# Layer 1 cut into row chunks of 4, 8, 8, 6 and 6 tiles instead of 4, 8, 8, 8 and 4, in a two-layer graph attention kernel

### What does this kernel compute?

```python
# layer 0
scores = (x @ W @ a1)[:, None] + (E @ W @ a2)[None, :]
e = where(adj > 0, leaky(scores, 0.2), -9e15)
x = layernorm(x + elu(softmax(e, axis=1) @ E + x))
# layer 1
wh = x @ W1
e = where(adj > 0, leaky((wh @ a_src)[:, None] + (wh @ a_dst)[None, :], 0.01), -1e9)
x = layernorm(x + softmax(e, axis=1) @ wh + bias)
```

### What does the change do?

Both tuples belong to (layer 0, layer 1). Layer 0 stays as it is. In layer 1 the fourth chunk goes from 8 to 6 row tiles and the fifth from 4 to 6; the third chunk's seeded steps go from 20 to 16 and the fourth's from 10 to 18. The last chunk has no seeded step, before and after.

```diff
-WIDTHS = ((4, 8, 8, 8, 4), (4, 8, 8, 8, 4))
-SEEDS = ((29, 28, 28, 26, 24), (27, 20, 20, 10, 0))
+WIDTHS = ((4, 8, 8, 8, 4), (4, 8, 8, 6, 6))
+SEEDS = ((29, 28, 28, 26, 24), (27, 20, 16, 18, 0))
```

### What did one profiled run look like?

How to read it: one execution, slowest core, us unless ns; L and a number is a source line. 1 busy time by engine, 2 the same in 40 slices (tenths; PEclk the granted TensorE clock), 3 DMA queues, 4 the chain that set the end, 5 groups by cost and what they waited for, 6 DMA issues and landing times.

```text
span 632.5 us, 14283 instructions
## 1 busy us (share of the span) xinstructions
PE 503.1 (80%) x6039; PEld 234.2 (37%) x6039; DVE 558.5 (88%) x764; ACT 540.3 (85%) x626; POOL 161.4 (26%) x105
## 2 busy tenths in 40 slices
PE   1307667989989799999988977588888888899994
PEld 0204344434443334433445533243333333333352
DVE  4899999999799998989768897969988998889795
ACT  0869995999999997899989989578997999779883
POOL 1080100366026650277001001006101430121050
PEclk9999998989999999999999989689999999999997
DMA  8998985866667746550100100000000000000000
GB/s 196 406 362 297 348 317 194 278 237 220 227 207 268 260 141 235 191 168 2 35 20 1 37 2 2 28 8 2 10 8 28 1 18 16 4 1 18 1 19 10
DMA packets 18252, 76.16 MB, mean 120 GB/s; under 512 B 6300, under 2 KB 8524, under 8 KB 9996
## 3 DMA queue, kind: packets, MB, share of 16 engines
q1 hardware_dynamic: 17384, 74.89, 33.9%
q0 software_dynamic: 112, 0.28, 0.2%
q10 hardware_dynamic: 692, 0.08, 0.1%
HBM read 74.16 MB, written 1.09 MB: 119 GB/s over the span
## 4 chain that ended last, share of the span: by engine, by line
issue 29%; DVE 28%; PE 21%; ACT 18%; POOL 2%; DMA 1%; SPq 0%; POOLq 0%; ACTq 0%; DVEq 0%
ACT Pm L802 15%; DVE junk L932 14%; PE acc L1210 12%; PE zps L1271 6%; DVE zps L1089 5%; DVE v L909 3%; PE acc L1217 2%; ACT zps L794 2%; DMA VE<-in_L_gnn_entity_embs 1%; PE zps L1180 1%; POOL tAB L556 0%; DVE tot L996 0%; DVE tot L1001 0%; DVE Pm L841 0%; DVE s_col L1036 0%
## 5 line engine op out<-in xcount | busy, mean ns | idle before, releaser
L802 ACT ACTIVATE Pm<-zps,ebias 128x1024 f32<-128x1024 f32 (+1 forms) x320 | 291.8, 933 | 49.8 <-DVE zps L1089 44.4
L794 ACT ACTIVATE zps<-S_row,ntau_col 128x1024 f32<-128x1024 f32 (+1 forms) x210 | 200.0, 955 | 5.7
L1271 PE MATMUL zps<-D,v 128*128 128x128 bf16 x2048 | 164.3, 224 | 32.7 <-ACT zps L794 18.3
L1271 PEld LDWEIGHTS zps<-D,v 128*128 128x128 fp8e4 x2048 | 119.1, 99 | 173.2 <-ACT zps L794 82.1
L1210 PE MATMUL acc<-Pm,X 128*32 128x512 f32 (+2 forms) x1280 | 142.1, 532 | 31.0 <-ACT Pm L802 27.4
L1210 PE MATMUL acc<-Pm,VE 128*32 128x512 f32 (+2 forms) x1280 | 144.9, 525 | 24.2 <-ACT Pm L802 17.2
L932 DVE CUSTOM_DVE_ANT_0 junk<-v,adj_in 128x2048 int8<-128x2048 int8 (+3 forms) x80 | 153.9, 1951 | 3.6 <-ACT adj_in L681 3.6
L932 DVE CUSTOM_DVE_ANT_0 junk<-v,u_row 128x2048 int8<-128x2048 int8 x64 | 155.3, 2439 | 0.2
L1089 DVE SCALAR_TENSOR_TENSOR zps<-S_row,tau_col,zps 128x1024 f32<-128x1024 f32 (+1 forms) x110 | 113.4, 1052 | 40.3 <-PE zps L1271 39.6
L1217 PE MATMUL acc<-Pm,ones 128*32 128x256 f32 (+1 forms) x1280 | 86.1, 341 | 0.0
L539 POOL TENSOR_TENSOR tAB<-flag,totW 128x520 f32<-128x520 f32 (+1 forms) x7 | 9.9, 1409 | 234.4 <-issue 138.0
(11 more groups left out here) (170 smaller groups left out, 247.1 us busy)
## 6 DMA issues: line engine op xcount, KB each, us to landing
adj_in<-in_adj SPq DMA_DIRECT2D x62, 1024.0 KB, 6.2
S_row<-S_rows_scratch SPq DMA_DIRECT2D x6, 512.0 KB, 4.1
Pm<-in_adj SPq DMA_DIRECT2D x2, 1024.0 KB, 7.5
S_row<-S_rows_scratch SPq DMA_DIRECT2D x3, 256.0 KB, 3.1
out<-tAB SPq DMA_DIRECT2D x3, 256.0 KB, 2.6
adj_in<-u_row_scratch SPq DMA_DIRECT2D x2, 256.0 KB, 3.5
S_row<-S_rows_scratch POOLq DMA_DIRECT2D x1, 256.0 KB, 8.6
out<-tAB SPq DMA_DIRECT2D x2, 128.0 KB, 2.0
```

What stands on the lines that cost most here:

```text
L794: a.activation(mask_of(n), S_row[:, C % 2, 0:R(C) * P], ACT.Relu, bias=ntau_col[:, layer(C), n % JT:n % JT + 1]).then_inc(seed_done, 1)
L802: a.activation(Pm_of(k, 0, R(C) * P), mask_of(k), ACT.Exp, bias=ebias[:, layer(C), int(seeded(k)), J:J + 1])\
L1271: last = t.matmul(mask[:, r * P:(r + 1) * P], v[:, chunks[C][1] + r, J * P:(J + 1) * P], D[:, C % 2, PART * second + r, :], start=(r * P % ...
```

### How fast was the old version?

| | us |
|---|---|
| median of 3 runs | 635.17 (633.31 to 636.13) |
| the profiled execution's own time | 634.35 |
| its span in the trace | 632.5 |
| PE (TensorE matmul) busy | 503.1, 80% |
| DVE (VectorE) busy | 558.5, 88% |
| ACT (ScalarE) busy | 540.3, 85% |
| POOL (GpSimd) busy | 161.4, 26% |

### What happened to the run time?

The kernel now needs 1.3% more time.

| | before | after |
|---|---|---|
| median, us | 634.35 (4 runs) | 642.8 (641.2 to 644.61, 4 runs) |
| ratio to before | | 1.0129, 95% interval 1.0105 to 1.0153 |
| the profiled execution's own time, us | 634.35 | 641.2 |
| its span, us | 632.5 | 639.4 |
| PE, DVE, ACT, POOL busy, us | 503.1, 558.5, 540.3, 161.4 | 509.8, 560.5, 540.8, 168.7 |

The kernel is 1.3% slower. The "before" median has moved a little with one more run beside the change.

The account below looks back on a forecast made before the run. The prediction took VectorE to bound layer 1's third and fourth chunks and TensorE the fifth. Its terms, -4.5 - 6.5 + 13 + 1 = +3 us, gave 638.2 us, range 633.5 to 642.5.

Parts of the forecast that it names:

- The direction: Whole kernel: slower by over 0.5% was given 0.48, within 0.5% 0.42, faster by over 0.5% 0.1.
- Fifth chunk: Layer 1's fifth chunk: TensorE bounds it at 1.2 us a step, 38.4 us for 32, taken as 39: 13 more.
- the loss of the two-step run-ahead: Fifth chunk: three masks in flight instead of six, 3.4 us per three steps, just short of TensorE's rate, little slack left.
- Tail: Behind the fifth chunk, 9.5 us: half as much again of 4.34 us VectorE work and the final product, perhaps 1 more.
- Fourth chunk: Layer 1's fourth chunk: TensorE falls to about 39 us, VectorE sets it at about 50.5 with gaps: 6.5 us less.
- Third chunk: Layer 1's third chunk: VectorE bounds it; maxima give 9.8 us less, passes 5.1 more; 4.5 taken off, to 58.5 us.
- fastest case: Third and fourth chunks evenly loaded shrink to 56.5 and 47.5 us, fifth takes only 37.5; with the tail 633.2 us.
- the path through the three masks in flight: Fifth chunk: product, turning, VectorE and ScalarE passes plus handovers, 3.4 us per three steps, just short of TensorE's rate.

### Why was the prediction too low?

The main cause of the measured outcome is the fifth chunk of layer 1. TensorE alone fills it, before and after, and the change gives it six tiles in place of four: it grows from 25.48 to 39.89 us with TensorE busy 39.18 of them. With each product matmul in that chunk cut to half of its columns, the chunk falls by 5.8 us and the kernel from 642.8 to 637.35; with 8 of its 32 steps taken off VectorE the chunk stays at 40.2 us. The new widths without the new seed counts take 649.33 us against 634.69 before, the new seed counts without the widths 639.8.

The direction was the likeliest one of the forecast, and its main mechanism, TensorE's work moved into a chunk where nothing else hides it, is what the runs show. The step that failed is the sizing of its terms, the fifth chunk's above all: they added up to 3 us more, the spans differ by 6.9, and the time, 642.8 us, lies just above the range that ended at 642.5. All four terms erred to the same side, and two of them rest on a bound that the runs don't bear out:

- **Fifth chunk, forecast 13 us more, measured 14.4.** The forecast scaled 0.80 us for a four-tile step to 1.2 for six, 38.4 us for 32 steps, and took 39; the step takes 1.22 us and the chunk 39.89. Another 0.5 us of the miss is the chunk before, read as 26 us from a rounded window where it took 25.48. TensorE goes through rounds of turning and product: a round of eight tiles takes 1.55 us and one of six 1.22, from which an estimate is 0.16 us a tile and 0.25 us fixed. The old last chunk was narrow enough to put two steps into one round (16 rounds of eight tiles); at six tiles every step is a round of its own, 32 in all. By that estimate 64 more tiles are 10.4 us and 16 more rounds 4.0, together 14.4; scaling everything by 6/4 counted 2 us of those 4. Nor does narrowing the fourth chunk save a round there. TensorE's busy time over the three chunks, which scaling by tiles holds constant, rose from 130.0 to 133.6 us. The forecast had the loss of the two-step run-ahead in view, but priced it as latency, which had slack, and not as TensorE time.
- **Tail, forecast 1 us more, measured 2.2.** Half as much again on 4.34 us of VectorE work was called 1 us together with the product. VectorE's part is 1.2 us, and GpSimd's power (1.01 to 1.32 us), two more matmuls of the projection (0.71 to 0.94) and ScalarE's copies (0.83 to 1.04) come on top, each on the path, since almost nothing runs side by side in the tail.
- **Fourth chunk, forecast 6.5 us less with VectorE as its bound, measured 5.9.** The size was near in part by luck. With four of its twelve row maxima cut short, 7.9 us of VectorE work, the chunk takes 51.91 us against 51.94 with all of them in full at the same granted clock, 0.97, for ScalarE runs its seeds and exponentials back to back in the last third. Earlier ScalarE waits for VectorE; that the two take turns as the bound, which would make the chunk longer than either's busy time (45.1 and 43.8 us of 51.05), is read from the trace and not tried. The forecast also added 5 to 6 us of gaps "seen in the third chunk", where its rows give 63 - 58.33 = 4.7; with that the term would have been 7.6 us less and further off.
- **Third chunk, forecast 4.5 us less with VectorE as its bound, measured 3.5.** VectorE's four maxima fewer were to give 9.8 us and its four added passes to take 5.1. With the new widths and the old 20 seeds, so without the added passes, VectorE's busy time falls by 10.4 us and the chunk only from 62.48 to 59.25, ScalarE being busy 56.28 of it; with 16 seeds it takes 58.95. The saving is that of the narrower next chunk, the new seed count adds nothing, and the size was near by luck: once the maxima are gone, the third chunk no longer follows VectorE.

The forecast's fastest case has a slip in it: its own chunk times, with the tail's 1 us, come to 3.5 us less, 631.7 us and not 633.2.

The forecast also judged the path through the three masks in flight to be just short of TensorE's rate. The trace of the changed kernel agrees: the exponential of a step ends at 614.55 us, about 0.4 us before its product starts at 614.93.

Beside the 6.9 us between the two profiled spans, some executions of the changed kernel are slower at a lower mean granted clock: 641.2 and 641.4 us at 0.971, inside the forecast's range, and 644.2 and 644.6 at 0.956 and 0.959, beyond it. That puts the median over the profiled execution by 1.6 us. The fourth chunk alone took 51.05 us at a granted clock of 1.00 and 51.94 at 0.97, the latter in the kernel that differs only in the fifth chunk's product of half the columns. Why the granted clock differs from execution to execution was not tried.

### What carries over to other kernels?

Before work is moved between stages, write down for each stage which engine fills it, and which comes next. Charge the move at the full price in the stage whose bound it adds to, and credit only the gap to the next engine where it is taken away: here 14.4 us against 5.9. Count rounds as well as elements: here a width of four tiles let two steps share a round and its fixed cost, and a width of six paid that cost in every step. When an experiment is to halve an engine's time, see first in the trace what that time is made of; leaving out matmuls that run beside others leaves it as it was.

### What did the runs show of the hardware?

**Matmuls on different column groups cost one.** A product of fp32 matmuls 32 columns wide, writing four groups of 32 partitions, takes 0.85 us for 384 columns (0.78 from start to start); with two of the four left out it takes 0.84 (0.77), and with all four at 192 columns 0.53 (0.46). The Trainium skill, page "TensorE: Matmul & The Clock Gate", section "🔬 Part 3: Packing small matmuls — row/col tiling", says that such matmuls run concurrently in the array; the trace agrees.

**VectorE's row maxima and GpSimd wait for each other.** From the changed kernel's fourth chunk (spans on GpSimd are rough):

```profile
540.69 1.29 POOL L547 TENSOR_TENSOR o<-o,tAB 128x520 f32<-128x520 f32 x1
540.71 3.42 DVE L932 CUSTOM_DVE_ANT_0 junk<-v,adj_in 128x2048 int8<-128x2048 int8 x1
...
548.24 2.24 DVE L932 CUSTOM_DVE_ANT_0 junk<-v,adj_in 128x2048 int8<-128x2048 int8 x1
548.40 2.98 POOL L551 TENSOR_TENSOR o<-o,rden 128x512 f32<-128x512 f32 x1 [6.41 <-DVE rden L583]
```

The row maximum that starts 0.02 us behind a GpSimd operation of 1.29 us takes 3.42 us, 1.14 more than the usual 2.28. The GpSimd operation that starts 0.16 us behind a row maximum takes 2.98 us and ends 0.9 us after the maximum. The same one took 1.04 us in the kernel before, beside a VectorE pass at L1089:

```profile
552.95 1.04 POOL L551 TENSOR_TENSOR o<-o,rden 128x512 f32<-128x512 f32 x1 [6.95 <-DVE rden L583]
```

GpSimd's busy time in the fourth chunk rises from 9.45 to 18.70 us with the same eight operations; five of them take 2.2 to 3.4 us where they took 1.0 to 1.3, and each of the five overlaps a row maximum. The Trainium skill, page "SBUF — State Buffer", section "🔬 SBUF: two separate sides", says that the two engines share a pair of ports that one operation holds to its end, and that a VectorE operation with two SBUF inputs takes it against a GpSimd operation that reads SBUF. The row maximum is such an operation, as `v` and the row of terms it reads both lie in SBUF. By that rule the later of the two waits for the earlier to end, and the trace agrees to within 0.2 us.
